# One pass for two half-tile chunks, and a new VectorE order around the first gate/up tile

## The diff under test

In the half tile VectorE and ScalarE treat chunks 0 and 1, and then 2 and 3, together: one multiply, one magnitude, one sign and three of the four quantising operations run over all 128 partitions instead of twice over 64; the clip stays one operation a chunk, since its results go to different columns. TensorE's third and fourth chunk wait for ScalarE to have read their bank (`silu_ok`) instead of for VectorE's multiply. VectorE makes the flag of tile 1 after the first pair. The second half of the copy of the last batch's attention (`attn_high` on ScalarE, `attn_low` on VectorE) moves from the half tile to after tile 1 on ScalarE and after tile 2 on VectorE. VectorE's order in tile 1 is written out by itself: the scales of tile 2 and the errors of its weights come ahead of the second token sum, and the last quantising of tile 1's first half moves into tile 2 (`late`).

```diff
@@ -753,7 +753,7 @@
             load_flag(0)
             for c in range(B):
                 if c >= 2:
-                    pe.wait_ge(inter_ok, c - 1)
+                    pe.wait_ge(silu_ok, c - 1)
                 half_job(ps[:, 2 + c % 2, :], c % 2, c).then_inc(gu_ready, 1)
                 if c == 1:
                     transpose_probs(B - 1)
@@ -1402,24 +1402,34 @@
                 quantise(job_number(n, p, 1), 1, act_q[:, par, c * CH:(c + 1) * CH])
-            for c in range(B):
-                buf, j = c % 2, c
-                dve.wait_ge(silu_ok, j + 1)
-                r = ROWS[c % 2]
-                nc.vector.tensor_tensor(sig0[r, buf, :], sig0[r, buf, :], mag[r, buf, :],
-                                        ALU.mult).then_inc(inter_ok, 1)
-                if c == 0:
-                    prob_t_low(B - 1)
-                if c == B - 1:
-                    gate_0(1, 0, 1)
-                quantise(j, buf, act_q[r, HALF_SLOT, c * CH:(c + 1) * CH], r)
-                if c == 2:
-                    attn_low(B - 1)
-                    low_flags(1, 1, 1)
-            dve.wait_ge(attn_lo_ok, B * DT)
+            def half_inter(i):
+                dve.wait_ge(silu_ok, 2 * i + 2)
+                nc.vector.tensor_tensor(sig0[:, i, :], sig0[:, i, :], mag[:, i, :], ALU.mult).then_inc(inter_ok, 2)
+            def half_quantise(i):
+                done = 2 * i + 2
+                dve.wait_ge(mag_ok, done)
+                nc.vector.tensor_scalar(rnd, mag[:, i, :], HALVES_UP, HALVES, ALU.add, ALU.max).then_inc(rnd_ok, 2)
+                dve.wait_ge(rnd_ok, done)
+                nc.vector.tensor_scalar(tmp, rnd, HALVES_DOWN, ONES, ALU.subtract, ALU.add).then_inc(floor_ok, 2)
+                dve.wait_ge(floor_ok, done)
+                dve.wait_ge(sgn_ok, done)
+                nc.vector.scalar_tensor_tensor(sgn[:, i, :], tmp, ONES_DOWN, sgn[:, i, :],
+                                               ALU.subtract, ALU.mult).then_inc(signed_ok, 2)
+                dve.wait_ge(signed_ok, done)
+                for e in range(2):
+                    c = 2 * i + e
+                    nc.vector.tensor_scalar(act_q[ROWS[e], HALF_SLOT, c * CH:(c + 1) * CH], sgn[ROWS[e], i, :],
+                                            127.0, -128.0, ALU.min, ALU.max).then_inc(q_ok, 1)
+            half_inter(0)
+            prob_t_low(B - 1)
+            half_quantise(0)
+            low_flags(1, 1, 1)
+            half_inter(1)
+            gate_0(1, 0, 1)
+            half_quantise(1)
             def other_sum(k):
@@ -1436,32 +1446,46 @@
                 dve.wait_ge(t3_step, 5 * k + 4)
                 nc.vector.tensor_tensor(xn[:, 3, 1, k, :], w, xn[:, 3, 0, k, :], ALU.subtract).then_inc(t3_step, 1)
-            def first_half(n, par, before, prepare):
-                if before is None:
-                    dve.wait_ge(t_step, MADE_FIRST + 22 * T3_DVE)
-                    dve.wait_ge(gu_ready, B)
-                    other_sum(0)
+            def first_tile():
+                dve.wait_ge(t_step, MADE_FIRST + 22 * T3_DVE)
+                dve.wait_ge(gu_ready, B)
+                other_sum(0)
+                gate_1(1, 0, 1)
+                gu_scales(2, 0)
+                gate_0(1, 1, 1)
+                up_1(1, 0, 1)
+                inter_1(1, 0, 1)
+                off_grid(2, 0)
+                weight_sum(2, 0, 0)
+                for g in range(2):
+                    gu_error(2, 0, g)
+                other_sum(1)
+                for i in (2, 1, 3):
+                    weight_sum(2, 0, i)
+                gate_1(1, 1, 1)
+                quantise_1(1, 0, 1)
+                inter_0(1, 0, 1)
+            def first_half(n, par, before, prepare, late=None):
+                gate_0(n, 0, par)
+                up_1(*before)
+                if late is not None:
+                    quantise_0(*late)
+                inter_1(*before)
+                quantise_1(*before)
+                if prepare:
+                    gu_max(n + 1, 1 - par)
                 else:
-                    gate_0(n, 0, par)
-                    up_1(*before)
-                    inter_1(*before)
-                    quantise_1(*before)
-                    if prepare:
-                        gu_max(n + 1, 1 - par)
-                    else:
-                        dn_max(0, 0, 16, first=True)
-                    inter_0(*before)
+                    dn_max(0, 0, 16, first=True)
+                inter_0(*before)
                 gate_1(n, 0, par)
                 if prepare:
                     gu_scales(n + 1, 1 - par)
                 else:
                     dn_scales(0, 0)
-                if before is not None:
-                    quantise_0(*before)
-                else:
-                    other_sum(1)
+                quantise_0(*before)
             def second_half(n, par, prepare):
@@ -1486,8 +1510,8 @@
                 gate_1(n, 1, par)
                 quantise_0(n, 0, par)
-            def tile_b(n, par, first=False, prepare=True):
-                first_half(n, par, None if first else (n - 1, 1, 1 - par), prepare)
+            def tile_b(n, par, prepare=True, late=None):
+                first_half(n, par, (n - 1, 1, 1 - par), prepare, late)
                 second_half(n, par, prepare)
             def dn_max(h, par, count, first=False):
@@ -1517,8 +1541,9 @@
                 part_error(3 * h + (2 * (QKV + IT) + g + 2), dn_hi[par][:, lo:hi, :].rearrange("p i c -> p (i c)"),
                            unit[:, par, 0:1], w)
-            tile_b(1, 1, first=True)
-            tile_b(2, 0)
+            first_tile()
+            tile_b(2, 0, late=(1, 0, 1))
+            attn_low(B - 1)
             tile_b(3, 1)
             with dve.Fori(2, NI // 2) as pair:
                 tile_b(pair * 2, 0)
@@ -1757,42 +1782,36 @@
             def magnitude_sign(j, buf, r, src, scale, used, count):
-                later = not (isinstance(j, int) and j < 2)
-                if later:
-                    act.wait_ge(rnd_ok, j - 1)
+                act.wait_ge(rnd_ok, j - 1)
                 nc.scalar.activation(mag[r, buf, :], src, ACT.Abs, scale=scale).then_inc(mag_ok, 1)
-                if later:
-                    act.wait_ge(used, count)
+                act.wait_ge(used, count)
                 nc.scalar.activation(sgn[r, buf, :], src, ACT.Sign, scale=scale).then_inc(sgn_ok, 1)
-            def half_job(c, between=None):
-                buf, j = c % 2, c
-                bank = 2 + c % 2
+            def half_silu(c):
+                i, bank = c // 2, 2 + c % 2
                 r, o = ROWS[c % 2], ROWS[1 - c % 2]
-                act.wait_ge(gu_ready, j + 1)
-                nc.scalar.activation(sig0[r, buf, :], ps[r, bank, :], ACT.Silu, scale=descale[r, 0, 0:1])
-                if c >= 2:
-                    act.wait_ge(rnd_ok, j - 1)
-                nc.scalar.activation(mag[r, buf, :], ps[o, bank, :], ACT.Copy,
+                act.wait_ge(gu_ready, c + 1)
+                nc.scalar.activation(sig0[r, i, :], ps[r, bank, :], ACT.Silu, scale=descale[r, 0, 0:1])
+                nc.scalar.activation(mag[r, i, :], ps[o, bank, :], ACT.Copy,
                                      scale=descale[o, 0, 1:2]).then_inc(silu_ok, 1)
-                if between is not None:
-                    between()
-                act.wait_ge(inter_ok, j + 1)
-                magnitude_sign(j, buf, r, sig0[r, buf, :], 1.0, q_ok, j - 1)
-            def low_sums():
-                for g in range(2):
-                    gu_low_sum(1, 1, g)
-            half_job(0, lambda: prob_t_high(B - 1))
-            half_job(1, low_sums)
+            def half_magnitude(i):
+                act.wait_ge(inter_ok, 2 * i + 2)
+                nc.scalar.activation(mag[:, i, :], sig0[:, i, :], ACT.Abs).then_inc(mag_ok, 2)
+                nc.scalar.activation(sgn[:, i, :], sig0[:, i, :], ACT.Sign).then_inc(sgn_ok, 2)
+            half_silu(0)
+            half_silu(1)
+            prob_t_high(B - 1)
+            half_magnitude(0)
+            for g in range(2):
+                gu_low_sum(1, 1, g)
+            half_silu(2)
             for g in range(2):
                 gu_low(1, 1, g)
-            half_job(2)
-            attn_high(B - 1)
-            half_job(3)
+            half_silu(3)
+            half_magnitude(1)
             def silu_0(n, p, par):
                 act.wait_ge(gate0_ok, unit_count(n, p, 1))
@@ -1901,6 +1920,7 @@
                 second_half(n, par, prepare)
             tile_b(1, 1, first=True)
+            attn_high(B - 1)
             tile_b(2, 0)
             with act.Fori(1, NI // 2) as pair:
                 tile_b(pair * 2 + 1, 1)
```

## What the kernel has to compute

```python
xn = layernorm(x)                      # x: (4, 512, 1024), 2048 tokens
x + attention(xn) + ffn(xn)

def attention(xn):                     # one head of 256 per batch of 512 tokens
    q, k, v = split(xn @ Wqkv + bqkv)
    return softmax(q @ k.T / sqrt(d)) @ v @ Wo + bo

def ffn(xn):                           # 2752 inner rows = 21 tiles of 128 and half a tile of 64
    gate, up = (xn / 128) @ w_gate.T, (xn / 128) @ w_up.T
    inter = silu(gate) * up
    inter_q = trunc(clip(inter * 128, -128, 127))     # int8 values
    down = inter_q @ w_down.T
    return trunc(clip(down * 128, -128, 127))
```

## Where the time went without the edit

| | before |
|---|---|
| time, median of 3 runs | 946.06 us (945.94 to 948.26) |
| the profiled execution's own time | 945.15 us |
| its span | 943.4 us |
| TensorE (PE) busy | 921.6 us, 98% |
| VectorE (DVE) busy | 790.8 us, 84% |
| ScalarE (ACT) busy | 580.5 us, 62% |
| GpSimd (POOL) busy | 178.4 us, 19% |
| granted TensorE clock, mean | 0.991 |

### One profiled run, no edit

The page is one execution under the profiler, slowest core; times in us unless marked ns, Lnnn a source line. Parts: engine busy times, 40 slices in busy tenths (PEclk is TensorE's granted clock), DMA queues, the critical chain, the costliest instruction groups (busy, mean ns, idle before and its releaser), DMA issues.

```text
span 943.4 us, 13812 instructions
## 1 busy us (share of the span) xinstructions
PE 921.6 (98%) x4532; PEld 446.5 (47%) x4532; DVE 790.8 (84%) x1457; ACT 580.5 (62%) x852; POOL 178.4 (19%) x236
## 2 busy tenths in 40 slices
PE   7999999998999999999999999999999999999997
PEld 6566565653444444444444444444444343444443
DVE  7888596577988888888888888888888878998975
ACT  5553434646677766666666666677767555566651
POOL 0008999999000000000000000000000000000000
PEclk8999999998999999999999999999999999999999
DMA  7420200102011111111111111111123774444421
GB/s 269 164 90 1 90 0 22 46 1 90 14 66 64 65 68 67 67 67 67 67 67 67 67 67 67 67 67 67 67 87 114 321 292 157 157 156 156 156 100 45
DMA packets 18745, 87.79 MB, mean 93 GB/s; under 512 B 2320, under 2 KB 3600, under 8 KB 12688
## 3 DMA queue, kind: packets, MB, share of 16 engines
q1 hardware_dynamic: 18704, 87.24, 25.2%
HBM read 67.84 MB, written 18.35 MB: 91 GB/s over the span
## 4 chain that ended last, share of the span: by engine, by line
PE 86%; DVE 7%; DMA 3%; ACT 2%; issue 1%; SPq 0%; ACTq 0%; DVEq 0%
PE ps L789 52%; PE ps L980 12%; PE ps L941 4%; PE ps L619 2%; PE ps L623 2%; PE ps L621 2%; DMA tx<-x_feat 2%; PE ps L667 2%; PE ps L646 2%; PE ps L632 1%; PE ps L634 1%; PE ps L636 1%; PE ps L589 1%; PE ps L600 1%; PE ps L604 1%
## 5 line engine op out<-in xcount | busy, mean ns | idle before, releaser
L789 PE MATMUL ps<-xn,gu_s 128*128 128x512 f16 x672 | 158.8, 379 | 0.2 <-DVE work L1372 0.2
L789 PE MATMUL ps<-xn,gu_w 128*128 128x512 f16 x672 | 152.8, 380 | 4.7 <-DVE has_lo L1121 3.6
L789 PE MATMUL ps<-tx,gu_s 128*128 128x512 f16 x672 | 154.1, 383 | 0.1
L789 PEld LDWEIGHTS ps<-xn,gu_w 128*128 128x128 f16 x672 | 65.8, 98 | 85.1 <-DVE has_lo L1121 4.1
L789 PEld LDWEIGHTS ps<-tx,gu_s 128*128 128x128 f16 x672 | 66.2, 99 | 81.1 <-issue 2.9
L789 PEld LDWEIGHTS ps<-xn,gu_s 128*128 128x128 f16 x672 | 65.7, 98 | 79.5 <-DVE work L1372 0.7
L1360 DVE SCALAR_TENSOR_TENSOR work<-work 128x512 f16<-128x512 f32 (+1 forms) x120 | 84.7, 706 | 4.2
L789 PE MATMUL ps<-tx,gu_w 128*128 128x512 f16 x336 | 79.4, 379 | 0.7 <-DVE work L1378 0.7
L439 POOL PARTITION_ALL_REDUCE has_lo<-lo_sum x28 | 10.5, 374 | 353.7 <-ACT gu_w L1693 253.6
L1353 DVE TENSOR_SCALAR work<-work 128x512 f32<-128x512 f32 (+1 forms) x120 | 51.8, 432 | 26.7 <-ACT work L1763 26.6
L1763 ACT ACTIVATE work<-work 128x512 f32<-128x512 f32 (+1 forms) x88 | 55.0, 625 | 31.0 <-DVE work L1384 21.2
(11 more groups left out here) (225 smaller groups left out, 1763.9 us busy)
## 6 DMA issues: line engine op xcount, KB each, us to landing
gu_in<-w_gu SPq DMA_DIRECT2D x21, 1024.0 KB, 4.8
spare<-w_down SPq DMA_DIRECT2D x7, 1408.0 KB, 7.0
spill<-act_q SPq DMA_DIRECT2D x19, 512.0 KB, 2.6
xn<-spill SPq DMA_DIRECT2D x4, 2048.0 KB, 11.7
tx<-x_feat SPq DMA_DIRECT2D x8, 1024.0 KB, 5.7
gu_in<-x_tok SPq DMA_DIRECT2D x8, 512.0 KB, 3.8
gu_w<-x_tok SPq DMA_DIRECT2D x8, 512.0 KB, 6.3
out<-tx SPq DMA_DIRECT2D x16, 256.0 KB, 2.8
```

Source lines behind the costliest of these rows:

```text
L789: mm = nc.tensor.matmul(ps[:, bank, :], w[k], x[k][part], start=(start and k == 0 and part == 0), stop=(k == HK - 1 and part == 1), skip_g ...
```

## Expected

TensorE was taken to bound the kernel from 224 us on; 946.06 us less 5.9 us (3.6 pause, 2.2 low clock, 0.1 multiply wait) plus 0.8 us of new waits gave about 941.0 us, range 939.4 to 943.8.

## On the chip

The edit hardly moved the run time (+0.27%).

| | before | after |
|---|---|---|
| time, median of 20 runs each | 945.66 us (944.66 to 948.26) | 948.37 us (947.45 to 950.88) |
| ratio, with its 95% interval | | 1.0027 (1.0020 to 1.0034) |
| span of the profiled execution | 943.4 us | 946.9 us |
| VectorE busy | 790.8 us | 785.4 us |
| ScalarE busy | 580.5 us | 577.5 us |

The change made the kernel 2.7 us slower, though it took 5.4 us of work from VectorE and 3.0 us from ScalarE.

The account below looks back on a forecast made before the run.

Parts of the forecast that it names:

- The flag will be ready in time: Tile 1's low-part flag on VectorE, placed behind the first pair's chain: made near 221 us, ahead of TensorE's need at 227.2.
- The pause and the low clock behind it give back 5.9 us: TensorE in tile 1: 3.6 us pause at the flag, 2.2 us half-rate products, 0.1 us multiply wait; 5.9 us at most.
- 0.8 us of small new waits in all: TensorE's next needs, in tiles 1 and 2, come 6 us sooner while VectorE still has work: 0.8 us taken off the gain.
- The slack of gate_1 will shrink to a few tenths: VectorE's gate_1, ending 1.5 us before TensorE's products at 243.13 need it, keeps a few tenths of that slack.
- Tile 2 was only said to be pressed: Deferred quantising and attention copy press on the second tile, where VectorE is about 90% busy; within the 0.8 us of waits.
- Without the pause the clock will not fall: Behind the flag's place in tile 1: no clock drop; about 4.3 us of products at half rate give back 2.2 us.
- VectorE is relieved by 8 us here: Around the half tile and tile 1: deferred attention copy and pairing take some 8 us off VectorE.
- The way to the other side, named at 947 us: VectorE's chain sets the first two tiles, small waits return the 3.6 us, clock dips, tile 2 adds a us; slower 0.05.

## Looking back

### Why the forecast of a faster kernel was wrong

The main cause of the measured outcome (948.4 us against 945.7): the change removed TensorE's 3.60 us pause at the flag of tile 1 and the low clock behind it, but TensorE then stood twice for 3.24 us, and each time lost 1.5 us more to the low clock, because VectorE was not ready with what TensorE needed next. The first of these pauses ends with VectorE's addition gate_1 of tile 1, the second with gate_0 of tile 2 (TensorE goes on in the bank that such an addition reads, so it waits for it). The second pause came from the new order of VectorE's operations in tile 1: with the old order put back, and all else of the change kept, that pause was gone and the kernel took 944.5 us. The change without its new order is thus 1.3 us faster than the kernel before (ratio 0.9982, 0.9972 to 0.9992); the new order costs 3.9 us and turns this into a loss.

- **The flag will be ready in time: right.** It was forecast for about 221 us, was begun at 221.4 and was ready at 221.8; TensorE never waits for it.
- **The pause and the low clock behind it give back 5.9 us: right in its sum, wrong in its reason.** TensorE could have started the products behind gate_1 of tile 1 about 12.7 us after tile 1's first product, where before it did so after 19.1 us: 6.4 us sooner, of which 6.2 us are pauses and low clock. But the forecast laid this to the flag, as a pause that lies on the path by itself. Moved alone in the kernel before, the flag brought nothing (946.2 us against 945.8, ratio 1.0007): TensorE went on for 8 products and then stood 5.31 us for gate_0 of tile 1, which came no sooner. What brought the time back was the flag together with a shorter chain to gate_0: with the paired chunks and the attention copy deferred, gate_0 starts 5.0 instead of 9.9 us after tile 1's first product, and the wait for it is 0.41 us. How much of this is due to the pairs and how much to the copy was not run.
- **0.8 us of small new waits in all: wrong. This is the step that failed.** The two new pauses and the low clock behind them cost 9.5 us. Some 0.5 us that the kernel before lost at the flag of tile 2 are gone, so 8.9 us stand against the 6.2 us that pauses and low clock at the front gave back, and the kernel is 2.7 us slower. The two bullets that follow say where the 9.5 us lie.
- **The slack of gate_1 will shrink to a few tenths: the term that was mis-sized, 4.7 us.** The slack of 1.5 us turned into a wait of 3.24 us with 1.5 us of low clock behind it. From the start of gate_0 to the end of gate_1 VectorE took 7.7 us before and 11.0 us after. With the 7.7 us the slack would have come out near nothing, as forecast (an estimate: 1.5 us of slack, plus the 4.9 us by which gate_0 starts sooner, less the 6.4 us by which TensorE comes sooner). What grew is the second pair's quantising, 5.5 us (3.0 us for the last chunk before), and the token sum, 4.2 us (3.3 us before). They now run beside GpSimd's own sums. With GpSimd held back until gate_1 was done, the same quantising took 2.4 us, gate_1 came 4.8 us sooner, and the pause was gone.
- **Tile 2 was only said to be pressed: 4.7 us.** Here the new order acts. It takes the second token sum out of a time in which VectorE otherwise stands idle (1.79 us waiting for ScalarE and 0.39 us for TensorE) and puts gate_1 of the second half ahead of inter_0, VectorE's multiply for the first chunk, which so starts 3.0 us later than in the old order; and it moves a quantising from behind inter_0 into tile 2. Behind inter_0 comes a trip through ScalarE, 4.5 us from the start of inter_0 to that of gate_0 of tile 2. The old order filled this trip with VectorE work; in the new one VectorE stands idle for 3.71 us of it. The deferred attention copy lies in the same trip; put back where ScalarE is idle, it took 1.0 us off the pause and 0.7 us off the time (the intervals of the two times overlap; the trace shows the same 0.7 us).
- **Without the pause the clock will not fall: right there, wrong further on.** It stayed at 1.00 where the old pause had been, but fell behind each new pause, to a mean of 0.66 over 5 us.
- **VectorE is relieved by 8 us here: too much.** Its busy time in the whole program fell by 5.4 us, and from 225 to 257 us by 3.4 us (29.0 to 25.6 us).
- **The way to the other side, named at 947 us (slower had a chance of 0.05), was what happened in the main.** It had the wait on gate_1, the renewed fall of the clock and VectorE's chain as the limit; it did not have the trip through ScalarE. It deserved more than 0.05, and the trace before gave the sign: VectorE was busy 29.0 of the 32 us from 225 to 257, and 2.1 of the 3.0 us left were waits for ScalarE.

Two more runs show how little there is to gain by moving work about. With the old order and gate_1 ahead of the first token sum, the first pause vanished and one of 3.63 us appeared at gate_0 of tile 1's second half; the time stayed (944.4 against 944.5 us). With GpSimd's sums held back, the first pause vanished, VectorE's later operations beside these sums got 5.6 us longer, and the time did not fall (949.2 us). With VectorE's token sums left out of the changed kernel, 7.6 us of work, the time fell to 942.1 us, and even then TensorE had pauses of 1.75 and 1.39 us. What the new order costs is thus shown. For the first pause it is shown that it is gone when GpSimd's sums do not run beside VectorE there, and that neither of the two ways of moving it gained anything; how much of the time the sharing with GpSimd costs in all stays open, since no kernel was run in which it is absent.

### What to carry to other kernels

The length of a wait is not yet the gain of removing it: follow the waiting engine to its next two or three needs and ask when each of them will be ready. If the next is ready no sooner, the wait only moves there (here from the flag to gate_0), and it takes a shorter chain to that one as well. When work is deferred, look at what the engine does meanwhile: an operation that an engine does while it would wait for another is worth more where it stands than later. And take an operation's duration from rows in which the same neighbours are busy as will be after the move.

### What the runs showed of the hardware that I had not expected

VectorE's operations got far longer beside a busy GpSimd. The two of them in the same places, in the changed kernel (GpSimd busy) and with GpSimd's sums held back until gate_1 of tile 1 was done (idle):

| VectorE operation, 128x512 | GpSimd busy | GpSimd idle |
|---|---|---|
| multiply of two operands in SBUF | 1.56 us | 0.69 us |
| first tensor_scalar of the quantising | 0.84 us | 0.42 us |
| second tensor_scalar | 1.19 us | 0.43 us |
| scalar_tensor_tensor, two operands in SBUF | 1.46 us | 0.69 us |
| the two clips of 64x512 | 1.80 us | 0.61 us |
| sum with one operand in PSUM (gate_0; busy: kernel before) | 0.69 us | 0.69 us |

GpSimd's timeline in the changed kernel, two of its operations:

```profile
226.20 1.15 POOL L538 TENSOR_TENSOR spare<-spare,xn 128x512 f32<-128x512 f32 x1
...
232.21 1.21 POOL L538 TENSOR_TENSOR spare<-spare,xn 128x512 f32<-128x512 f32 x1
```

In the kernel before, gate_0 started at 233.98 us, inside an operation of GpSimd from 233.24 to 234.39, and took its usual 0.69 us. In the changed kernel VectorE's multiply started at 226.34, inside the first of these, and ended at 227.90: that is the end of GpSimd's operation (227.35) plus 0.55 us, near the 0.69 us that it takes alone. The scalar_tensor_tensor that started at 232.51, inside the second, ended at 233.97, the end of GpSimd's (233.42) plus the same. The Trainium skill, page "SBUF — State Buffer", section "Who interferes with whom", says that VectorE and GpSimd share a pair of ports that one of them holds for a whole instruction while the other is blocked, and that an operation with at most one input in SBUF, outside VectorE's 2-port modes, does not contend. These rows agree with both: VectorE's operation ends about its own length after GpSimd's has ended, and the sum with an operand in PSUM keeps its 0.69 us.

Of the clock: behind pauses of 3.24 and 3.25 us 8 products took 3.4 to 3.5 us, and behind one of 3.63 us two groups of 8 took 3.59 and 3.04 us; behind one of 2.24 us two groups of 8 took 2.84 and 2.68 us, with a granted clock of 0.50 from 262 to 264 us, so a fall came there too; behind pauses of 0.41, 1.39 and 1.75 us the products ran at 1.89 us for 8, the full rate.
